# First images and votes loaded through two queues, and one rounding moved ahead of a difference

## The diff under test

SyncE loads images 0 and 2 and half 0 of each third; ScalarE issues images 1 and 3 and half 1 of each third in its own queue, behind its two small loads. VectorE rounds half 1 of the first third ahead of the first difference instead of behind it.

```diff
@@ helpers and block.sync
+        def votes_from(c, half):
+            return ins["votec"][:, KOFF[c][KH]:CHOFF[c + 1]] if half else ins["votec"][:, KOFF[c][0]:KOFF[c][KH]]
...
             def load_votes(c, half):
-                a = KOFF[c][KH * half]
-                b = CHOFF[c + 1] if half else KOFF[c][KH]
-                load(half_of(raw, c, half), ins["votec"][:, a:b], f"votes_in{c}_{half}")
-
-            for b in range(J):
+                load(half_of(raw, c, half), votes_from(c, half), f"votes_in{c}_{half}")
+
+            for b in range(0, J, 2):
                 load(X[:, b, :], ins["x"][b], f"x_in{b}")
             for c in range(NCH):
-                for half in range(2):
-                    load_votes(c, half)
+                load_votes(c, 0)
             load(w_rho[:, :, :], ins["w_rho"], "w_rho_in")
@@ block.scalar
             act.dma_start(wto[:, :], ins["wto_t"]).then_inc(sem("wto_in"), 16)
             act.dma_start(vec[:, :], ins["vecs"]).then_inc(sem("vec_in"), 16)
+            for b in range(1, J, 2):
+                act.dma_start(X[:, b, :], ins["x"][b]).then_inc(sem(f"x_in{b}"), 16)
+            for c in range(NCH):
+                act.dma_start(half_of(raw, c, 1), votes_from(c, 1)).then_inc(sem(f"votes_in{c}_1"), 16)
             act.wait_ge(sem("vec_in"), 16)
@@ block.vector
             relu_y(1)
+            round_votes(*ROUND_DVE[0])
             rT_lo(0)
-            round_votes(*ROUND_DVE[0])
             rT_lo(1)
```

## The program it belongs to

```python
y = conv1x1(x, W_to, b_to)                    # x (8,128,32,32) -> 32 channels
total = jnp.maximum(vote.sum(axis=0), 1.0)    # vote (1024, 89*30)
ht = jnp.einsum('bcp,pq->bcq', relu(y).reshape(B, 32, 1024), vote) / total
z = conv(ht, W_filt, 9 taps along rho) + b_filt
z = relu(batchnorm(z, gamma_f, beta_f))
iht = jnp.einsum('bcq,pq->bcp', relu(z), vote) / W
h2 = conv3x3(concatenate([y, iht]), W_cat) + b_cat
x1 = batchnorm(x + conv1x1(h2, W_from, b_from))
# then: Haar transform of x1, 1x1 fusion, spatial and channel gates,
# 1x1 projection, inverse Haar transform, + x1
```

## The kernel as it stood

| what | before |
|---|---|
| time, median of 3 | 123.0 us |
| time of the profiled execution | 122.61 us |
| its span, slowest core | 120.7 us |
| spans of the cores | 119.6 to 120.7 us |
| PE busy | 106.4 us (88%) |
| DVE busy | 63.0 us (52%) |
| ACT busy | 55.4 us (46%) |
| queue of SyncE (q1) | 21.42 MB, 58.5% of 16 engines |
| queue of ScalarE (q10) | 0.16 MB, 0.5% |
| share of the last chain: DMA raw<-votec | 12% |

### One profiled run, no edit

How to read it: one execution, slowest core, us unless ns; L and a number is a source line. 1 busy time by engine, 2 the same in 40 slices (tenths; PEclk the granted TensorE clock), 3 DMA queues, 4 the chain that set the end, 5 groups by cost and what they waited for, 6 DMA issues and landing times.

```text
span 120.7 us, 2851 instructions; the slowest of 8 cores (119.6 to 120.7 us)
## 1 busy us (share of the span) xinstructions
PE 106.4 (88%) x1190; PEld 72.2 (60%) x1190; DVE 63.0 (52%) x145; ACT 55.4 (46%) x105; POOL 19.0 (16%) x49
## 2 busy tenths in 40 slices
PE   6998999879999999989999899999997888898600
PEld 3421389638699769734689788766742246684400
DVE  0000496977653264858934960380059996223480
ACT  0005495236562135366993900570045997831600
POOL 7500000000000000000000000010069100590490
PEclk9999999999999999999999999999999999999965
DMA  2899999999999759999999548900000000000004
GB/s 67 207 284 312 304 319 294 371 301 243 253 234 343 310 118 246 242 249 394 335 311 326 221 114 225 374 17 5 5 0 5 0 0 0 0 0 0 5 8 179
DMA packets 6872, 21.81 MB, mean 181 GB/s; under 512 B 1152, under 2 KB 1544, under 8 KB 6856
## 3 DMA queue, kind: packets, MB, share of 16 engines
q1 hardware_dynamic: 6424, 21.42, 58.5%
q10 hardware_dynamic: 432, 0.16, 0.5%
HBM read 21.06 MB, written 0.52 MB: 179 GB/s over the span
## 4 chain that ended last, share of the span: by engine, by line
PE 54%; DMA 12%; issue 8%; DVE 8%; ACT 7%; SPq 5%; POOL 3%; POOLq 1%; DVEq 0%; ACTq 0%
PE psum L698 14%; DMA raw<-votec 12%; PE psum L777 12%; PE psum L687 8%; PE psum L638 5%; SPq L484 5%; ACT devs L1076 3%; PE psum L763 2%; PE psum L845 2%; PE psum L651 2%; PE psum L598 2%; PE psum L860 1%; PE psum L607 1%; DVE zst L1232 1%; ACT ht L939 1%
## 5 line engine op out<-in xcount | busy, mean ns | idle before, releaser
L687 PE MATMUL psum<-ht,w_rho_r 128*128 128x360 f32 (+1 forms) x72 | 13.1, 334 | 0.6 <-ACT ht L939 0.6
L687 PEld LDWEIGHTS psum<-ht,w_rho_r 128*128 128x128 f32 x72 | 11.9, 188 | 2.7 <-DVE w_rho_r L1273 1.0
L638 PE MATMUL psum<-ring,rT 128*128 128x200 f32 (+3 forms) x96 | 12.6, 283 | 0.3 <-DVE ring L1211 0.3
L569 POOL PARTITION_ALL_REDUCE inexact<-rest x1 | 0.5, 547 | 76.0 <-ACT image_piece L973 76.0
L607 PE MATMUL psum<-rT 128*128 128x512 f32 x34 | 10.8, 428 | 1.3 <-DVE X L1362 1.2
L638 PEld LDWEIGHTS psum<-ring,rT 128*128 128x128 f32 x96 | 11.6, 190 | 0.7 <-ACT rT L939 0.4
L698 PE MATMUL psum<-pad,w 32*32 32x512 f32 x288 | 11.0, 599 | 0.0
L1076 ACT ACTIVATE devs<-X,small 128x1024 f32<-128x1024 f32 x8 | 9.2, 1153 | 2.0 <-DVE small L1367 2.0
L698 PE MATMUL psum<-pad_i,w 32*32 32x512 f32 x288 | 10.1, 596 | 0.0
L777 PE MATMUL psum<-tiles_later,zT 120*128 120x128 f32 (+4 forms) x56 | 10.1, 334 | 0.0
L1362 DVE SCALAR_TENSOR_TENSOR X<-psum,vec,X 128x1024 f32<-128x1024 f32 x8 | 9.8, 1279 | 0.3 <-PE psum L829 0.3
(11 more groups left out here) (169 smaller groups left out, 154.9 us busy)
## 6 DMA issues: line engine op xcount, KB each, us to landing
image_piece<-rest SPq DMA_DIRECT2D x9, 552.0 KB, 12.8
X<-x SPq DMA_DIRECT2D x8, 512.0 KB, 12.7
back_piece<-rest SPq DMA_DIRECT2D x4, 552.0 KB, 11.4
tiles_first_in<-votet SPq DMA_DIRECT2D x4, 450.0 KB, 10.9
tiles_later_in<-votet SPq DMA_DIRECT2D x2, 570.0 KB, 7.8
raw_piece<-rest SPq DMA_DIRECT2D x2, 552.0 KB, 10.9
tiles_later_in<-votet SPq DMA_DIRECT2D x2, 510.0 KB, 10.7
raw<-votec SPq DMA_DIRECT2D x2, 440.0 KB, 12.1
```

The source lines that it names most:

```text
L638: mm = nc.tensor.matmul(out_[:, :, a * TH:b * TH], rT[:, l, k, g, :], votes_of(ring, u, k).rearrange("p (t q) -> p t q", t=RB), start=(k = ...
L687: mm = nc.tensor.matmul(o[:, c0:c0 + n], w_rho_r[:, wl, s, :], ht4[:, hl, b, ZSEG - n:ZSEG], start=first, stop=(s == 2 and hl == 1))
```

## Forecast, written ahead of the run

Until about 24 us it took the votes' landing and TensorE's chain to bind the kernel, everything behind following from TensorE; 0.8 - 0.5 = 0.3 us slower gave 123.3 us, range 121.7 to 124.5.

## On the chip

The edit cost 3.1% of the run time.

The kernel takes 127.02 us after the change (median of 5 runs, from 126.31 us), against 123.0 us before: 1.0306 times the time, interval 1.0251 to 1.036. The ratio is that of the fast runs alone; one of the five, with cores 0 to 3 at a lower granted clock, took 135.8 us. The profiled execution of after spans 122.7 to 125.1 us by core; before it was 119.6 to 120.7 us.

A forecast was written before the change was run, and what follows sets the result against it.

The forecast's parts named there:

- the earlier rounding: VectorE's rounding ahead of the second four products: removes a wait, but low parts come hardly sooner; 0.1 us at most.
- 0.16 us apart: Up to about 24 us, the votes' data chain and TensorE's product chain end 0.16 us apart, limiting a gain in one alone.
- the term of 0.8 us: At the image loads: pairs land together, so up to 1.3 us of projection falls behind the last landing; taken as 0.8 us.
- somewhat apart: Image pairs on two queues: ScalarE issues two small loads first, so the pair lands not quite together; 0.8 us taken.
- The gain of 0.5 us: At the start, 5 to 6 us: the second queue refills DMA engines from 164 to 307 GB/s, worth about 0.5 us.

## Afterwards

### Why the prediction was wrong

The prediction said 123.3 us, within 1%: 0.8 us lost as projection falls behind the last landing, less 0.5 us gained by filling the DMA engines at the start, and at most 0.1 us for the earlier rounding, which it left out of the sum. Measured were 127.02 us, 1.0306 times before (1.0251 to 1.036), outside the range of 121.7 to 124.5 us.

**The main cause** is that the images in ScalarE's queue land late, because two small loads stand ahead of them there and each takes as many of the queue's turns as an image. From 4 to 12 us SyncE's queue had 435 packets and ScalarE's 442 on the slowest core, with 1.43 and 0.78 MB; and 840 KB of votes from SyncE's queue landed, at 12.1 and 15.4 us, ahead of the fourth image, where all four images had stood ahead of the votes. The fourth image ended TensorE's wait at 15.92 us on the slowest core, against 12.02 us on that of before: 3.9 us (14.4 to 15.9 us over the cores, against 11.3 to 12.4 us). With the two small loads joined into one, and not a byte less, the second image came at 9.0 to 11.1 us instead of 11.3 to 12.5 us and the kernel took 124.82 us, 2.2 us less; with them split into four it came at 14.6 to 17.5 us and one run took 130.91 us. With them moved to SyncE's queue, SyncE's images were the late ones (11.35 and 15.07 us) and ScalarE's landed 5.2 us after issue. Taking the small loads out of the images' way is not enough, though: with all four images in SyncE's queue and only the votes split, the fourth image still came at 13.3 to 15.9 us, as it shared the engines with ScalarE's votes, and the kernel took 126.69 us.

**What bounds the kernel.** The prediction held that TensorE's chain and the votes' landing end 0.16 us apart, and that everything behind follows from TensorE. That stood: the wait for the last votes vanished, and the 4.37 us by which the last sum of votes is later on the slowest core are the 4.4 us by which its span is longer.

**The failed step is the term of 0.8 us.** The prediction let pairs of images land together, by its sum the last about when it did before, and took the two small loads for a matter of issuing, which sets the pair "somewhat apart". They are 16 and 16.5 KB, but on the DMA engines each counts as one load: 144 packets like an image. Third loads of the two queues landed within 0.4 us of each other on the slowest core, fifth loads within 0.7 us, whatever their sizes. So ScalarE's first image went with SyncE's third load, not with its first, and SyncE's votes had turns that the images had had before. Measured in place of 0.8 us were 3.9 us. The sign of the term was right, its mechanism and size were not.

The Trainium skill has the rule under "DMA: Bandwidth & Descriptors", section "Queues, rings and completion order": each engine goes round the queues it has work for and drains one packet, typically 9 to 17 descriptors, before it switches. The 435 and 442 packets and the pairs of loads, 9 of the profile's packets to an engine each, agree with it; whether a turn is one of these 9 or all of them no run here shows.

**The gain of 0.5 us was not there.** From 5 to 6 us the rate did rise on the slowest core, from 164 to 327 GB/s, but by 12 us it had moved 2.52 MB against 2.61 MB; over the eight cores it was 2.50 to 2.79 MB against 2.48 to 2.81 MB. "Trainium Kernel Development and Optimization" in the Trainium skill says under "Key Constraints" that issuing from several engines only saves issue time, as all queues run on the same 16 engines; these sums agree.

**A term was missing: the clock.** While TensorE waited for the second image from 8.7 to 12.5 us, its granted clock fell to 0.51 on the slowest core, and it projected the last image at 0.50. The first half of the projection followed 1.96 us after the fourth image instead of 1.08 us: 0.88 us more. So 3.9 and 0.88 us, less 0.4 us for waits that vanished, make the 4.4 us of the slowest core. Two cores kept the full clock from 8 to 18 us and were still 2.3 and 2.6 us longer than before, so the larger part of the loss needs no lower clock. Its price for the time is not isolated: with matmuls added to keep TensorE busy the clock held, but the kernel took 128.85 us, as new stops came later. With only the votes split the clock held on all cores and the kernel still took 126.69 us; but there 1.23 us on its slowest core was a wait for ScalarE, which rounded its late votes first.

**The earlier rounding** was put at no more than 0.1 us. With it alone the kernel took 0.9924 times before (0.99 to 0.9949); 0.25 us of that is seen between the relu and the first sum of votes. It is a gain, and no part of the loss.

### What to carry to other kernels

A second queue divided the same DMA engines by turns here, not by bytes: 435 and 442 packets with 1.43 and 0.78 MB. Before a load on the critical path is moved, count the loads ahead of it in its new queue and pair them with those of the other: a 16 KB load held the images back as an image would. And where an engine works through transfers as they land, as TensorE does with the images, look at their order first: in this kernel two queues that carried parts of one sequence moved no more bytes by 12 us and delivered votes ahead of images.

### What the runs showed of the hardware

Loads in the same place of the two queues landed together though their sizes differed: 400 KB with 512 KB at 12.1 and 12.5 us, 500 KB with 360 KB at 17.7 and 18.4 us. With four small loads ahead of the images the two queues had 553 and 564 packets from 4 to 12 us, with 1.82 and 0.22 MB. The exception was seen with the small loads first in SyncE's queue: on all eight cores the second of them landed 1.6 to 2.6 us ahead of its partner, on the slowest at 5.23 us against some 7.4 us. And with a dozen more matmul instructions on TensorE (six matmuls, each run as two, with their weight loads) stops of 0.4 and 1 us stood in groups that run through without them; no line of the profile names what ends them.
